# Row maxima one and a half groups ahead of the scores, and a first shift row written without transfers

### Which function is being tuned?

```python
x = x + 0.5 * ffn(layernorm(x))      # silu(g) * u, hidden 704
x = x + attn(layernorm(x))           # below
x = x + 0.5 * ffn(layernorm(x))

# attn, 16 heads, x is (4, 1024, 256)
q = einsum('bsh,oh->bso', x, q_w)             # 128 plain + 64 rotary per head
kvc = einsum('bsh,oh->bso', x, kv_down_w)     # latent 64 + rotary key 64
kv = layernorm(kv_lat) * ln_g + ln_b @ kv_up_w   # k_nope, v per head
scores = einsum('bqhd,bkhd->bhqk', query, key) / sqrt(192)
probs = softmax(scores)
ctx = einsum('bhqk,bkhd->bqhd', probs, v)
out = einsum('bsc,oc->bso', ctx, out_w)
```

### What does the change do?

Each group makes the second half of the next group's maxima and the first half of those of the group after it, in place of all four blocks of one group: in group n, pairs 0 and 1 make blocks 2 and 3 of group n + 1, pairs 2 and 3 blocks 0 and 1 of group n + 2. The turning of the maxima of group n + 1 moves from behind pair 1 to behind the first tile of pair 2, and ScalarE's part of it to behind the fifth exponential. For group 0 the maxima are turned by four transposes into one row of 512, which ScalarE and VectorE write straight into row `ONE` (now partition 0) of `q_hi` and `q_lo`. Ten warm-up transposes ahead of the loop go, and some work of group 0 changes place: the low part of queries 2 goes from GpSimd to VectorE, and their rounding on ScalarE goes behind the first two exponentials.

```diff
...
 HC = HT * P
 NH, DN, DPE, LAT = 16, 128, 64, 64
 HALF = DPE // 2
-ONE = LAT - 1
+ONE = 0
 PAIRS = NH // 2
 HG = 4
 NG = QT // HT * PAIRS
...
 GU = 2 * INTER
 GU_PIECES = [(0, 2 * P), (2 * P, 4 * P), (4 * P, 8 * P), (8 * P, GU)]
 WARM_UP = (28, 4, 12)
-BESIDE_MAXIMA = (14, 10)
+BESIDE_MAXIMA = (14, 0)
 GU_DVE = 2
 
 
...
         qcs = sbuf(top, "qcs", [P, 2, HC])
         q_sb = sbuf(top, "q_sb", [P, 2, HC])
         rotated = sbuf(top, "rotated", [P, 2, HC])
+        first_shift = C_BANK[0:1, :].rearrange("p (h q) -> p h q", h=2)
         sh_hi, sh_lo = (rotated[0:HG, i, 0:P].bitcast(F32R) for i in range(2))
         mx_half = sbuf(top, "mx_half", [P, 3, HG])
         mx = [sbuf(top, f"mx{i}", [P, HG]) for i in range(2)]
...
                     sp.wait_ge(at.shlo, n + 1)
                     sp.dma_start(f32(q_lo[n % Q_BUFS][ONE:ONE + 1, :, :]), f32(sh_lo)).then_inc(at.shift, 16)
 
-                for n in range(NG):
+                for n in range(1, NG):
                     sp.wait_ge(at.qlo, n + 1)
                     maxima_rows(n)
                     if n == PAIRS - LEAD_Q:
...
                 pool.wait_ge(pr.wo_lo, 2)
                 rotate(2)
                 output_weights_low(pool, 2)
-                low_queries(pool, nc.gpsimd, 2)
                 for n in range(NG):
                     for kt in range(KT):
                         if n == SECOND_NORM and kt == KT // 2:
...
 
                 def maxima_out(n):
                     act.wait_ge(at.mT, n + 1)
-                    reach(act, at.shift, 32 * n)
+                    reach(act, at.shift, 32 * (n - 1))
                     nc.scalar.activation(sh_hi, C_BANK[0:HG, 0:P], ACT.Copy, scale=-1.0
+                                         ).then_inc(at.shhi, 1)
+
+                def first_row():
+
+                    act.wait_ge(at.mT, 1)
+                    act.wait_ge(at.qhi, 1)
+                    nc.scalar.activation(q_hi[0][ONE:ONE + 1, :, :], first_shift, ACT.Copy, scale=-1.0
                                          ).then_inc(at.shhi, 1)
 
                 def exps(n, kt):
...
                 output_weights_high(act, 1)
                 key_high(act, 3)
                 values_high_beside(act, 3)
-                maxima_out(0)
+                first_row()
 
                 act.wait_ge(pr.consts, 3)
                 nc.scalar.activation(exp_ready[:, :], raise_p[:, :], ACT.Exp)
                 output_weights_high(act, 2)
-                queries_out(2)
                 act.wait_ge(f.d, 2 * CHUNKS)
                 for n in range(NG):
                     exps(n, 0)
                     exps(n, 1)
                     if n == 0:
+                        queries_out(2)
+                        maxima_out(1)
                         output_weights_high(act, 3)
                     if n >= 2:
                         context_out(n - 2)
...
                     exps(n, 3)
                     if n:
                         context_copy(n - 1)
-                    if n + 1 < NG:
-                        maxima_out(n + 1)
                     if n == 0:
                         latent_queries(n + LEAD_Q)
-                    for kt in range(4, KT):
+                    exps(n, 4)
+                    if n and n + 1 < NG:
+                        maxima_out(n + 1)
+                    for kt in range(5, KT):
                         exps(n, kt)
                     if n + LEAD_Q < NG:
                         queries_out(n + LEAD_Q)
...
                     nc.vector.scalar_tensor_tensor(sh_lo, C_BANK[0:HG, 0:P], -1.0, f32(sh_hi),
                                                    ALU.mult, ALU.subtract).then_inc(at.shlo, 1)
 
+                def first_row():
+                    dve.wait_ge(at.shhi, 1)
+                    dve.wait_ge(at.qlo, 1)
+                    nc.vector.scalar_tensor_tensor(q_lo[0][ONE:ONE + 1, :, :], first_shift, -1.0, f32(q_hi[0][ONE:ONE + 1, :, :]),
+                                                   ALU.mult, ALU.subtract).then_inc(at.shlo, 1)
+
                 def probabilities(n, kt):
                     if late(n):
                         dve.wait_ge(at.e, KT * n + kt + 1)
...
                 next_maxima()
                 last_maxima()
                 key_low(dve, 3)
-                maxima_out(0)
+                first_row()
                 maxima(1, 0)
                 maxima(1, 1)
                 rotate(2)
...
 
                         maxima(1, 2)
                         maxima(1, 3)
+                        low_queries(dve, nc.vector, 2)
+                        maxima_out(1)
                         maxima(2, 0)
+                        rotate(LEAD_Q)
+                        probabilities(0, 3)
                         maxima(2, 1)
-                        maxima_out(1)
-                        rotate(LEAD_Q)
-                        maxima(2, 2)
-                        probabilities(0, 3)
-                        maxima(2, 3)
                         low_queries(dve, nc.vector, LEAD_Q)
                         continue
                     ahead = n + LEAD_M < NG
-                    if ahead:
-                        maxima(n + LEAD_M, 0)
+                    if n + 1 < NG:
+                        maxima(n + 1, 2)
                     if by_vector(n - 1, 7):
                         probabilities(n - 1, 7)
                     if n >= 2:
...
                         dve.wait_ge(at.xres, 1)
                         nc.vector.memset(step[:, :], 0.0)
                         norm_stats(dve, LAST)
-                    if ahead:
-                        maxima(n + LEAD_M, 1)
+                    if n + 1 < NG:
+                        maxima(n + 1, 3)
                     if by_vector(n, 1):
                         probabilities(n, 1)
                     if n + 1 < NG:
                         maxima_out(n + 1)
+                    probabilities(n, 3)
                     if ahead:
-                        maxima(n + LEAD_M, 2)
-                    probabilities(n, 3)
+                        maxima(n + LEAD_M, 0)
                     normalise(n - 1)
                     if by_vector(n, 5):
                         probabilities(n, 5)
                     if ahead:
-                        maxima(n + LEAD_M, 3)
+                        maxima(n + LEAD_M, 1)
                     if n + LEAD_Q < NG:
                         low_queries(dve, nc.vector, n + LEAD_Q)
                     if n == PAIRS + 1:
...
 
                 def maxima_out(n):
                     pe.wait_ge(at.mx, HG * n + HG)
-                    if n == 0:
-                        pe.wait_ge(f.xadd, 2 * CHUNKS)
+                    if n == 1:
+                        pe.wait_ge(at.shlo, 1)
                     reach(pe, at.cT_lo, n - 2)
                     pe.transpose(C_BANK[0:HG, 0:P], mx[n % 2][:, :], ident[:, :]).then_inc(at.mT, 1)
+
+                def first_row():
+                    pe.wait_ge(at.mx, HG)
+                    pe.wait_ge(f.xadd, 2 * CHUNKS)
+                    for b in range(HG):
+                        ins = pe.transpose(C_BANK[0:1, b * P:(b + 1) * P], mx[0][:, b:b + 1], ident[:, :])
+                    ins.then_inc(at.mT, 1)
 
                 def scores(n, kt):
 
                     if n == 0 and kt == 0:
                         pe.wait_ge(kv.k_lo, 4)
                         pe.wait_ge(at.mx, HG + 1)
+                        pe.wait_ge(at.shlo, 1)
                     if kt == 0:
-                        pe.wait_ge(at.shift, 32 * (n + 1))
+                        reach(pe, at.shift, 32 * n)
                         pe.wait_ge(at.qlo, n + 1)
                     reach(pe, at.e, KT * n + kt - 1)
                     keys = slice(kt * P, (kt + 1) * P)
...
                 next_maxima(2)
                 pe.wait_ge(pr.wo_sb, 2)
                 keep_warm(BESIDE_MAXIMA[0], WO_BANK)
-                maxima_out(0)
+                first_row()
 
                 maxima(1, 0)
                 maxima(1, 1)
...
                         scores(n, 2 * p)
                         if n == 0 and p == 0:
                             maxima(1, 2)
+                        if p == (2 if n else 1) and n + 1 < NG:
+                            maxima_out(n + 1)
                         scores(n, 2 * p + 1)
                         if n == 0:
                             if p == 0:
+                                fold_output(pe, 3)
                                 maxima(1, 3)
-                                fold_output(pe, 3)
-                            maxima(LEAD_M, p)
-                        elif n + LEAD_M < NG:
-                            maxima(n + LEAD_M, p)
+                        elif p < 2 and n + 1 < NG:
+                            maxima(n + 1, p + 2)
+                        if n == 0 and p in (1, 2):
+                            maxima(2, p - 1)
+                        if n and p >= 2 and n + LEAD_M < NG:
+                            maxima(n + LEAD_M, p - 2)
```

(6 more changed lines are left out.)

### What did one profiled run look like?

One profiled execution on the slowest core, in us unless ns is written; L12 is line 12 of the kernel. 1 busy time (PEld: TensorE's weight loads), 2 busy tenths in 40 slices (PEclk: granted clock), 3 DMA queues, 4 the chain that ended last, 5 costly groups with the idle time before them and its releaser, 6 DMA issues. The chain is left out here.

```text
span 331.0 us, 5724 instructions; the slowest of 8 cores (330.2 to 331.0 us)
## 1 busy us (share of the span) xinstructions
PE 320.9 (97%) x1896; PEld 258.5 (78%) x1896; DVE 254.0 (77%) x422; ACT 228.9 (69%) x422; POOL 227.0 (69%) x207
## 2 busy tenths in 40 slices
PE   8999999988998999999999999999999999999996
PEld 7976989976666777787787877877778767778896
DVE  3487988788878797787877877879778778875632
ACT  2657443514568898887888888879887898767332
POOL 3573854766279998887887888877888798443423
PEclk9999999999999999999999999999999999999999
DMA  6999200000000000000000000000000000000000
GB/s 162 321 338 326 86 0 18 0 3 0 1 2 0 0 2 1 2 0 16 0 3 1 3 0 0 3 0 0 2 1 2 0 1 2 0 4 0 0 34 32
DMA packets 4748, 11.37 MB, mean 34 GB/s; under 512 B 624, under 2 KB 3568, under 8 KB 4080
## 3 DMA queue, kind: packets, MB, share of 16 engines
q1 hardware_dynamic: 4432, 10.88, 10.3%
q10 hardware_dynamic: 288, 0.14, 0.1%
HBM read 10.43 MB, written 0.52 MB: 33 GB/s over the span
## 5 line engine op out<-in xcount | busy, mean ns | idle before, releaser
L1086 ACT ACTIVATE prob<-s_pair,raise_p 128x512 f32<-128x512 f32 x128 | 87.5, 688 | 30.0 <-PE s_pair L1590 26.7
L851 POOL TENSOR_TENSOR odd_lows<-prob,p_hi 128x512 f16<-128x512 f32 x53 | 73.0, 1392 | 22.2 <-ACT p_hi L1098 18.6
L851 POOL TENSOR_TENSOR even_lows<-prob,p_hi 128x512 f16<-128x512 f32 x53 | 72.5, 1380 | 19.8 <-ACT p_hi L1098 15.4
L1334 DVE TENSOR_REDUCE mx<-pre_bank 128x1 f32<-128x1024 f32 x58 | 70.8, 1221 | 16.9 <-PE pre_bank L1540 16.3
L1098 ACT ACTIVATE p_hi<-prob 128x512 fp32r<-128x512 f32 x120 | 75.6, 630 | 0.0
L1590 PE MATMUL s_pair<-q_hi,kst_lo 128*128 128x512 f32 x128 | 52.1, 407 | 0.0
L1590 PE MATMUL s_pair<-q_hi,kst_hi 128*128 128x512 f32 x128 | 50.1, 392 | 0.0
L1590 PE MATMUL s_pair<-q_lo,kst_hi 128*128 128x512 f32 x128 | 50.0, 391 | 0.0
L1607 PE MATMUL pair<-p_hi,vst 128*128 128x512 f32 x128 | 40.0, 394 | 0.0
L1540 PE MATMUL pre_bank<-kst_hi,q_hi 128*128 128x512 f32 x116 | 37.4, 403 | 1.4 <-DVE mx L1334 0.8
L1540 PEld LDWEIGHTS pre_bank<-kst_hi,q_hi 128*128 128x128 f32 x116 | 20.5, 188 | 11.3 <-issue 6.1
(11 more groups left out here) (243 smaller groups left out, 770.5 us busy)
## 6 DMA issues: line engine op xcount, KB each, us to landing
qn_raw<-in_qn SPq DMA_DIRECT2D x2, 1024.0 KB, 15.8
ow_raw<-in_ow SPq DMA_DIRECT2D x1, 2048.0 KB, 20.2
kvu<-in_kvu SPq DMA_DIRECT2D x1, 1024.0 KB, 11.3
qp_raw<-in_qp SPq DMA_DIRECT2D x1, 1024.0 KB, 20.4
dn_raw<-in_dn SPq DMA_DIRECT2D x1, 768.0 KB, 14.5
x<-in_x SPq DMA_DIRECT2D x2, 256.0 KB, 4.1
gu_raw<-in_gu SPq DMA_DIRECT2D x2, 256.0 KB, 6.1
gu_raw<-in_gu SPq DMA_DIRECT2D x1, 512.0 KB, 7.1
```

Source lines behind the costliest of these rows:

```text
L851: vec.tensor_tensor(p_lo[n % 2][:, kt, :], prob[:, kt % PROB_BUFS, :], f32(p_hi[:, kt % SPLIT_BUFS, :]), ALU.subtract).then_inc(done, 1)
L1086: nc.scalar.activation(prob[:, kt % PROB_BUFS, :], S_BANK[kt % 2], ACT.Exp, bias=raise_p[:, :], scale=SCALE).then_inc(at.e, 1)
L1334: nc.vector.reduce_max(mx[n % 2][:, b:b + 1], maxima_bank(n, b), AX).then_inc(at.mx, 1)
```

### How long did it take before?

| | |
|---|---|
| time, median of 3 runs | 333.14 us |
| profiled execution | 332.76 us, span 331.0 us |
| TensorE (PE) busy | 320.9 us, 97% |
| VectorE (DVE) / ScalarE (ACT) / GpSimd (POOL) busy | 254.0 / 228.9 / 227.0 us |
| granted TensorE clock | 1.000 on all cores |
| PE busy, 80 to 110 us | 27.41 of 30 us |
| PE busy, 200 to 280 us | 79.91 of 80 us |
| DVE / ACT / POOL busy, 200 to 280 us | 65.88 / 67.70 / 65.44 us |

### What was expected?

The prediction took TensorE to set the time in the attention loop. From 333.1 us it took 1.0 for the start and added 2.8 for loop waits, giving 334.9, stated as 334.6 for the last two groups; range 331.6 to 336.8.

### What happened to the run time?

New time over old: 1.0245, so slower.

The changed kernel took 341.48 us (median of 4 runs, 338.90 to 343.23) against 333.15 us (median of 4, of which one took 340.23); ratio 1.0245, 95% interval 1.0161 to 1.0328. The profiled execution took 338.9 us. That number is made of two things that the core view separates: seven cores are at 332.9 to 333.7 us (330.2 to 331.0 before), and one is far longer. In the other three executions one or two cores stood out likewise (340.2; 341.3 and 338.6; 339.0), and the rest were at 332.8 to 335.8.

The account below looks back on a forecast made before the run.

Parts of the forecast that it names:

- a gain of 1.0 us at the start of the loop: Start: dropped transposes and transfers, less the one-row operation's delay, with exponentials starting earlier, together gain 1.0 us.
- a new wait of 0.2 us in each of 14 groups: Loop: ScalarE's later read of the turned maxima makes TensorE's context transposes wait 0.2 us a group, 2.8 us in all.
- The shorter lead can bring nothing in the loop: Loop: TensorE, busy 79.91 of 80 us, keeps the same work, so the shorter lead gains nothing and only adds waits.
- the warm-up transposes and the two transfers: Start: dropping ten transposes saves at most 1.07 us; without two transfers the shift row is ready earlier, by about 89.0.
- 0.7 us for the one-row operation on VectorE: Start: the 512-wide operation delays the next block maxima by an estimated 0.7 us; TensorE waits for those after the first scores.
- figure for a loop without a wait, 331.9 us: Rival, loop: ScalarE reaches the turned maxima a quarter microsecond earlier, no wait, only the start's gain; no separate chance given.
- 0.3 us for the last two groups: Loop's end: the last two groups, which had no maxima, may take their share into idle time; 334.9 becomes 334.6.

### Why the prediction missed

The prediction was 334.6 us, in a range of 331.6 to 336.8: a gain of 1.0 us at the start of the loop, against a new wait of 0.2 us in each of 14 groups. The time first measured was 341.48 us, 2.45% slower (interval 1.61 to 3.28%), outside the range.

**The main cause of the 8.3 us.** 2.7 us of them are the change's own, on every core: on a chip where no core was disturbed the changed kernel took 335.71 us against 332.99 (five executions, 335.30 to 335.95, ratio 1.0082, 1.0068 to 1.0096). The other 5.6 come from single cores, of which the slowest sets the time, and in the one execution with a trace (338.90 us) the cause is a collision of two engines 40 us ahead of the changed code. GpSimd's low part of the query weights began at 37.39 us and VectorE's value product at 37.54; the product took 3.41 in place of 1.21 us, TensorE idled 2.03 us for the operand behind it, and then ran at a granted clock of 0.57 from 44 to 48 us, with matmuls 0.43 us apart in place of 0.23. That core took 337.0 us, its neighbours 332.9 to 333.7.

With the collision made on every core the changed kernel took 339.61 us: 339.25 to 339.67 in four executions, with cores up to 337.7, and 341.83 in the fifth, where the second half of the input had also come late on two cores, with cores up to 339.9. The other three of the first executions (340.98 to 343.23, longest cores 339.0, 340.2 and 341.3) have no trace. That they met this collision and a late load together is the likeliest reading and is not shown; the core of 341.3, and one of 338.6 at a clock of 1.000, lie above anything that the forced collision gave (339.9, and 335.8 at that clock). With GpSimd made to wait for the product the changed kernel took 335.59 us (335.33 to 335.78): the 2.7 us are there without a collision.

**The sum had no term for it.** The product led by 0.37 to 0.49 us on all eight cores of the kernel before; in the changed kernel's trace the lead went from 0.48 us down to 0.15 us behind, and the four small ones (0.15 us or less) are those of the four cores on which VectorE had waited 0.34 to 0.62 us for the second half of the input. The step that failed was to take the stretch ahead of the change as the same in both, and so to put it at nothing. Single long cores are not the changed kernel's alone: in 17 executions on another chip the kernel before had one (334.1 to 336.4 us against 331) in four, though no trace shows what made them long. Whether the change makes them more frequent is open: all four executions first measured had one, at least two of twelve on a second chip, and none of five on a third.

The Trainium skill, "SBUF — State Buffer", section "Who interferes with whom", says that a VectorE instruction with two SBUF inputs contends with a GpSimd instruction that reads SBUF, and "Issue order, not op shape, decides who blocks." The trace agrees: both operations read two SBUF tensors, and the product took 1.21 us where it began first and 3.31 to 3.41 where it began 0.14 to 0.16 us behind. With 0.09 to 0.10 us between the two starts that the profile shows, VectorE still went first (the product took 1.16 us), so shown starts this close do not tell the order.

**The loop's wait: right in mechanism, a little larger in each group.** The prediction said that ScalarE's read of the turned maxima, put behind the fifth exponential and a rounding, would let VectorE finish only after TensorE wants the bank back for the context transposes, 0.2 us a group. The transposes started 0.72 us behind the context matmul in place of 0.46. With ScalarE's read put ahead of the exponential again they started 0.45 us behind it, a steady group took 13.23 in place of 13.53 us, and the cores 330.7 to 331.3 in place of 333.0 to 333.5: the wait is worth 0.30 us a steady group, but 2.2 to 2.3 us in all. The two do not multiply up, because the early read costs something in group 1: its turn comes late there, ScalarE waits 1.14 us for it, and from that turn to the next the kernel takes 13.96 in place of 12.56 us.

**"The shorter lead can bring nothing in the loop": wrong.** The prediction reasoned that TensorE's work in the loop stays the same and that it is never idle there. From group to group the kernel before took 13.39 us, and with the wait gone the changed one took 13.23. Before, the first maxima block of a group was for queries whose rounding had ended 0.1 us earlier (212.39, the block at 212.49), 0.41 us behind the matmul ahead of it; with the shorter lead it is 0.23, and these 0.18 us are about the 0.16 between 13.39 and 13.23; no run sets this wait apart. A TensorE that the profile shows busy for 79.91 of 80 us hid it, since the modelled ends of the matmuls cover it. With the wait for the bank and this gain together the steady loop lost 0.14 us a group (13.53 against 13.39), where 0.2 was forecast.

**The start: gained 0.6 us, not 1.0, and it was given back.** The prediction dropped the warm-up transposes and the two transfers from the time and set against them 0.7 us for the one-row operation on VectorE. On one core without a collision the first score of group 1 came at 102.83 us against 104.58 (0.22 of that from the stretch before it), of which four maxima matmuls of 0.23 are work put off: 0.6 us are left. The first row was written at 88.37 us, but the scores' bank still held a maxima block, whose maximum the row's operation on VectorE (0.68 us, as estimated) had put back to 89.50, and TensorE waited 0.57 us for it: ahead of the first scores, and not behind them as predicted. In group 1 the turn waited 0.69 us for a block's maximum, and from the first score of group 1 to its context transposes the changed kernel took 10.92 in place of 9.76 us. No run puts a price on this alone. (The prediction's figure for a loop without a wait, 331.9 us, does not follow from its terms either: 333.1 less 1.0 is 332.1, and 331.8 with the 0.3 for the last groups.)

**The last groups took nothing into idle time.** The prediction allowed 0.3 us for the last two groups, which had had no maxima to make. Between the last turns of the maxima the changed kernel took 12.52 and 12.20 us, the kernel before 12.14 and 10.90; the two blocks put off came back there in full, 1.68 us against the 0.92 of their four matmuls. The allowance was wrong.

The ledger of that core: 1.75 us earlier at group 1 and 3.85 us more from there to the end make the 2.1 us between the spans of 333.0 and 330.9. The change's own cost of 2.7 us stands against 1.5 forecast. Its 335.71 us would lie inside the range, but with some luck: a loop cost taken too large (0.2 us in place of 0.14 a group) made up for part of what was lost in group 1 and in the last groups, which the sum did not count as a cost.

### What carries over to other kernels?

Look, in the stretches that a change does not touch, for two engines whose order is settled by a few tenths of a microsecond, and give that order a wait: the slowest of eight cores sets the time, so what strikes few cores lengthens many executions (in the kernel before, single cores were long 4 times in 136, which made 4 of 17 executions long). A buffer that three engines hand round has to be read early by each of them, even where the reader is not the bottleneck; one exponential and one rounding ahead of a 0.25 us read cost 0.3 us in every steady group. The early read pays only where what is read is ready: where it came late, the reader waited 1.14 us with its other work behind it. And a matmul engine that shows 100% busy can still wait: read the distances between the starts.

### What did the runs show of the hardware?

- After the same idle of 2.0 us TensorE's granted clock fell to the lower of its two levels (1.2 of 2.4 GHz; matmuls 0.43 in place of 0.23 us apart) on four cores of eight in the kernel before with the collision made, and did not on the other four; where it fell the core was 1.5 to 2.9 us longer than where it did not (334.5 to 334.9 against 332.0 to 333.0).
- GpSimd's instruction is shown as started up to 0.10 us ahead of VectorE's although VectorE went first (its product took 1.16 us, and GpSimd's pair 5.87 in place of the 4.76 that it took alone); with 0.14 to 0.16 us between them it was GpSimd that went first (product 3.31 to 3.41 us).
- An operation of VectorE with one tensor input was held up too: two normalisations of 128 x 256 took 3.20 us where they met GpSimd's first part, and the same two 1.13 to 1.15 on cores where they did not.
